# Four layers of attention and feed-forward on one core: denominators from a column of ones, the division by query row, and a new order around it

### What does this kernel compute?

```
q = x @ Wq + bq ;  k = ctx @ Wk + bk ;  v = ctx @ Wv + bv        (16 heads of 8)
s = q k^T * scale  (+ bias or mask)
p = exp(s - max s) ;  o = (p @ v) / sum(p)      (layer 3: sum(p) + 1e-6)
out = o @ Wo + bo   (layer 3: no output projection)  ;  x = x + out
```

### What does the change do?

- The padded values carry a column of ones for each head. A head now owns a block of 16 columns: eight values, a one, seven zeros (`vpad` is set so once, in the setup). `values` (16 products as `numerators` before) gives numerators and denominator together, in two halves of 128 columns of `back`; `denominators` and `onesp` are gone. The weights' columns are reordered on the host so that heads fall where they are needed.
- What `values` leaves is turned: ScalarE copies 128x256 out of PSUM (`copy_values`), and TensorE multiplies both halves by a constant that picks 9 of 16 rows (`by_row`, two products with 72 columns). VectorE's `divide` then works on queries in rows: a reciprocal of 128x16, then one product of 128x128 into `o_sb`.
- For the output projection the result is turned back: a transposition on TensorE (`turn_out`, behind `less_max`) and a copy on ScalarE (`copy_out`, between the two exponentials). Stage 3 needs neither these nor its old transposition: `add_out` adds `o_sb` itself.
- Order: VectorE makes the values of `nxt` in place of `now`, and later in its step; `new_stats` stands ahead of the second maxima; TensorE has `turn_max` amid the score products, `project_v` ahead of `turn`, and new waits ahead of `values` and `project`; in a stage's opening the values are projected first.

The diff, cut to its core:

```
-        onesp = sb("onesp", [P, HG, HG * DH])
-        rec = sb("rec", [P, 2, P])
+        rec = sb("rec", [P, 2, NH])
+        pv_sb = qk[:, 0:2, P:3 * P]
+        o_sb = qk[:, 0:2, 3 * P:4 * P]
-        num_ps, den_ps, v_ps = (back[:, k * P:(k + 1) * P] for k in range(3))
+        v_ps = front[:, 2 * P:3 * P]
+        pv_ps, oT_ps, tr_ps = back[:, 0:2 * P], back[:, 0:P], back[:, 2 * P:2 * P + NH * (DH + 1)]
...
-                    turn_max(I)
                     for k in range(HG):
+                        if k == 2:
+                            turn_max(I)
...
-                def numerators(I):
+                def values(I):
...
-                def denominators(I):
-                    t, j = I
-                    for k in range(HG):
-                        for g in range(NG):
...
+                    for b in range(2):
+                        for k in range(2):
+                            for g in range(NG):
+                                of = slice(g * 32, g * 32 + 32)
+                                h = g * HG + 2 * b + k
+                                mm = pe.matmul(pv_ps[of, b * P:(b + 1) * P], vpad[0:nk, j, 2 * k + b, of],
+                                               ex[0:nk, j, h * P:(h + 1) * P], start=b == 0 and k == 0, stop=k == 1,
+                                               skip_group_check=True)
                     mm.then_inc(S["pv_ready"], 1)
 
+                def by_row(I):
+                    pe.wait_ge(S["pvs_ready"], nth("pvs_ready", s, num(I)))
+                    for b in range(2):
+                        mm = pe.matmul(tr_ps[:, b * 72:b * 72 + 72], pv_sb[:, j, b * P:(b + 1) * P], pick9,
+                                       start=True, stop=True)
+                    mm.then_inc(S["tr_ready"], 1)
+
+                def turn_out(I):
+                    pe.wait_ge(S["o_ready"], nth("o_ready", s, num(I)))
+                    pe.transpose(oT_ps, o_sb[:, j, :], ident).then_inc(S["oT_out"], 1)
+
                 def project_out(I):
-                    pe.wait_ge(S["o_ready"], nth("o_ready", s, num(I)))
-                    if s == 3:
-                        mm = pe.transpose(o_ps, oT[:, j, :], ident)
...
+                    pe.wait_ge(S["oT_ready"], nth("oT_ready", s, num(I)))
+                    pe.matmul(o_ps, oT[:, j, :], wm[:, 3, :], start=True, stop=True).then_inc(S["wo_ready"], 1)
...
+                def copy_out(I):
+                    act.wait_ge(S["oT_out"], nth("oT_out", s, num(I)))
+                    act.copy(oT[:, j, :], oT_ps).then_inc(S["oT_ready"], 1)
+
+                def copy_values(I):
+                    act.wait_ge(S["pv_ready"], nth("pv_ready", s, num(I)))
+                    act.copy(pv_sb[:, j, :], pv_ps).then_inc(S["pvs_ready"], 1)
...
                 def divide(I):
-                    dve.wait_ge(S["pv_ready"], nth("pv_ready", s, i))
+                    dve.wait_ge(S["tr_ready"], nth("tr_ready", s, i))
+                    by_head = tr_ps.rearrange("p (h e) -> p h e", e=DH + 1)
+                    den = by_head[:, :, DH]
...
                     dve.reciprocal(rec[:, j, :], den).then_inc(S["rec_ready"], 1)
-                    dve.tensor_tensor(oT[:, j, :], num_ps, rec[:, j, :], ALU.mult).then_inc(S["o_ready"], 1)
+                    dve.tensor_tensor(o_sb[:, j, :].rearrange("p (h e) -> p h e", e=DH), by_head[:, :, 0:DH],
+                                      bl(rec[:, j, :], DH), ALU.mult).then_inc(S["o_ready"], 1)
...
 def body(I, has):      (VectorE)
-                    if has(0):
-                        values_in(I)
                     if has(1):
                         maxima(nxt, (0, 1))
...
                     if has(1):
+                        if has(2):
+                            dve.wait_ge(S["xcT_ready"], nth("xcT_ready", s, num(I) + 2))
+                        if has(-1):
+                            dve.wait_ge(S["pv_ready"], nth("pv_ready", s, num(I) - 1))
+                        values_in(nxt)
+                    if has(-2):
+                        new_stats(done)
+                    if has(1):
                         maxima(nxt, (2, 3))
                         max_parts(nxt)
```

More of the change, by code:

```diff
@@ L598, in body @@
                         scores_by_key(now, not has(-1))
+                    if has(0):
                         less_max(now)
+                    if has(-2) and s != 3:
+                        turn_out(done)
                     if has(1):
                         scores_by_query(nxt, False, 0)
-                    if has(-2):
+                    if has(-2) and s != 3:
                         project_out(done)
-                    if has(2):
-                        turn(far)
                     if has(0):
@@ L917, in body @@
                         copy_max(I)
+                    if has(0):
                         exps(I, 0)
+                    if has(-2) and s != 3:
+                        copy_out(item(I, -2))
+                    if has(0):
                         exps(I, 1)
@@ L921, in body @@
                         copy_turned(item(I, 2))
+                    if has(-1):
+                        copy_values(item(I, -1))
                     if has(3):
```

100 lines of the change are left out of this document (57 added, 43 removed).

### Where does the old version spend its time?

How to read it: one execution, slowest core, us unless ns; L and a number is a source line. 1 busy time by engine, 2 the same in 40 slices (tenths; PEclk the granted TensorE clock), 3 DMA queues, 4 the chain that set the end, 5 groups by cost and what they waited for, 6 DMA issues and landing times.

```text
span 3618.6 us, 141723 instructions
## 1 busy us (share of the span) xinstructions
PE 3002.0 (83%) x56486; PEld 2095.1 (58%) x56487; DVE 2335.0 (65%) x6150; ACT 1443.2 (40%) x2942; POOL 762.8 (21%) x1063
## 2 busy tenths in 40 slices
PE   3999985899998998999997799992999994008994
PEld 2777764677773445777743566661677764006773
DVE  5777779677776776777743677777677776202223
ACT  3444444444443334444442344446344434002331
POOL 1333310333320000000001222220000003574553
PEclk9999995899999998999988899996899995558997
DMA  7233232222240000000000111112000001112214
GB/s 198 75 75 75 73 91 76 54 47 45 45 128 1 0 0 14 9 10 9 9 1 0 23 18 18 17 28 88 19 20 20 20 20 47 39 37 71 72 46 151
DMA packets 245531, 161.61 MB, mean 45 GB/s; under 512 B 102868, under 2 KB 219514, under 8 KB 244358
## 3 DMA queue, kind: packets, MB, share of 16 engines
q1 hardware_dynamic: 236166, 145.67, 15.4%
q0 software_dynamic: 9216, 13.88, 1.2%
HBM read 107.89 MB, written 56.82 MB: 46 GB/s over the span
## 4 chain that ended last, share of the span: by engine, by line
PE 76%; DVE 9%; issue 5%; POOL 4%; ACT 2%; SPq 2%; DMA 1%; ACTq 0%; DVEq 0%; POOLq 0%
PE ps L573 9%; PE ps L582 9%; PE ps L550 8%; PE ps L516 5%; PE ps L521 5%; PE ps L704 5%; PE ps L824 4%; PE ps L834 4%; PE ps L490 4%; PE ps L544 3%; PE ps L592 3%; POOL slots L1763 3%; PE ps L491 2%; PE ps L496 2%; DVE rec L1288 2%
## 5 line engine op out<-in xcount | busy, mean ns | idle before, releaser
L1257 DVE TENSOR_REDUCE negmax<-ps 128x4 f32<-128x480 f32 (+1 forms) x1280 | 787.4, 656 | 297.9 <-PE ps L521 297.9
L900 ACT ACTIVATE ex<-ps 120x1024 f32<-120x1024 f32 (+1 forms) x640 | 620.4, 1021 | 340.4 <-PE ps L560 340.4
L889 ACT ACTIVATE qk<-ps,qbias 128x128 f32<-128x128 f32 x320 | 117.6, 368 | 771.2 <-PE ps L491 771.2
L1707 POOL TENSOR_SCALAR ffb<-ffb 128x480 bf16<-128x480 int32 (+1 forms) x128 | 232.4, 1816 | 727.3 <-PE ps L560 605.9
L550 PE MATMUL ps<-qk 32*120 32x128 f32 (+1 forms) x10240 | 377.5, 285 | 0.6 <-issue 0.6
L573 PE MATMUL ps<-ex,vpad 120*32 120x128 f32 (+1 forms) x10240 | 347.1, 276 | 1.1 <-issue 1.1
L582 PE MATMUL ps<-ex,onesp 120*32 120x128 f32 (+1 forms) x10240 | 346.4, 276 | 0.0
L550 PEld LDWEIGHTS ps<-qk 32*120 32x120 f32 (+1 forms) x10240 | 314.3, 183 | 22.4 <-issue 0.7
L1237 DVE SCALAR_TENSOR_TENSOR qk<-ps,cols,cpack 128x480 f32<-128x480 f32 (+1 forms) x320 | 231.7, 724 | 128.8 <-ACT qk L889 127.2
L582 PEld LDWEIGHTS ps<-ex,onesp 120*32 120x32 f32 (+1 forms) x10240 | 261.4, 110 | 69.9 <-issue 69.8
L573 PEld LDWEIGHTS ps<-ex,vpad 120*32 120x32 f32 (+1 forms) x10240 | 260.7, 110 | 41.4 <-issue 1.6
(11 more groups left out here) (224 smaller groups left out, 5092.9 us busy)
## 6 DMA issues: line engine op xcount, KB each, us to landing
ffb<-b_dram SPq DMA_DIRECT2D x256, 90.0 KB, 2.2
ctx_sb<-in_ctx SPq DMA_DIRECT2D x256, 60.0 KB, 1.8
ffb<-in_mask SPq DMA_DIRECT2D x256, 60.0 KB, 2.0
slots<-xw SPq DMA_DIRECT2D x1, 10560.0 KB, 30.9
h_all<-slots SPq DMA_DIRECT2D x40, 264.0 KB, 2.8
z<-xw SPq DMA_DIRECT2D x1, 8192.0 KB, 24.9
b_dram<-bparts SPq DMA_DIRECT2D x64, 90.0 KB, 1.8
w_sb<-in_L_W SPq DMA_DIRECT2D x2, 2048.0 KB, 10.2
```

What stands on the lines that cost most here:

```text
L900: act.activation(ex[0:nk, j, c * 1024:(c + 1) * 1024], b_ps[c][0:nk, :], ACT.Exp).then_inc(S["e_ready"], 1)
L1257: dve.tensor_reduce(negmax[:, j, HG * g:HG * g + HG], a_ps[g % 2][:, 0:HG * nk].rearrange("p (a n) -> p a n", a=HG), AX.X, ALU.max, negate ...
L1707: pool.tensor_scalar(mask4[:, j, :, :].rearrange("p c n -> p (c n)"), raw[:, j, :, :].rearrange("p c n -> p (c n)"), 0.0, MASKED, ALU.is_e ...
```

### How fast was the old version?

| | |
|---|---|
| time, median of 3 runs | 3623.54 us (3618.13 to 3624.65) |
| the profiled execution | 3620.76 us |
| its span, first to last instruction | 3618.6 us |
| busy: TensorE, VectorE, ScalarE, GpSimd | 83%, 65%, 40%, 21% |
| chain of work that ended last: TensorE's share | 76% |

### What did the forecast say?

TensorE's list was taken to set an item's time in the attention stages, with a gap only in stage 3. Terms +23 - 80 + 4 = -53 us from 3620.76 gave 3568, as median 3571 us; range 3500 to 3650.

### What happened to the run time?

New time over old: 0.988, so faster.

The changed kernel takes **3578.76 us** (median of four runs, 3576.81 to 3630.62), the kernel before 3623.38 beside it: 44.6 us less, a ratio of 0.988 with a 95% interval of 0.986 to 0.990. One run of the four, at 3630.62 us with a granted clock of 0.853, stands apart from the others and is left out of the ratio. The prediction was 3571 us. The profiled execution took 3580.31 us, its span is 3578.5 (3618.6 before), and its mean granted clock is 0.905 (0.911 before).

A forecast was written before the change was run, and what follows sets the result against it.

The forecast's parts named there:

- The forecast case: Whole kernel: 3571 us, 1.5% faster, with the gain in stage 3; chance 0.72.
- Stages 0, 1, 2 and 4, +0.09 us an item, +23 us: Per item: +0.65 wait for `copy_out` behind the first exponential, -1.01 denominators, +0.45 `by_row`; 4 x 64 items.
- Stage 3, -1.25 us an item, -80 us: Item from 7.09 to 5.84 us: denominators, wait for VectorE's product, stall and transposition go, `by_row` comes.
- `by_row`, 0.45 us: TensorE, every item: four passes of 0.112 us each; low end 0.25 us, high end 0.77.
- What is late next: Three chains, (a) to (c), that come near to holding up TensorE, with 0.06 to 0.2 us to spare.
- Chain (a): Maxima: VectorE's 1.64 us from second half's end to `mparts_ready`, under 1.94 us of TensorE work from `project` to the turn.
- Chains (b) and (c): (b) Copy of the turned maxima, 0.06 us spare; (c) `project` waiting for `values_in`, with about 0.7 us over it.
- The ends, +4 us: Stage openings and last items: about +1 us each, +4 in all with stage 3's shorter tail.
- The clock: Granted clock stays at 1.00, with TensorE's busy share near 93% in stages 0, 1, 2 and 4.
- The rival: Clock falls to a mean grant of 0.90 because TensorE idles in four stages: +180 us, 3751; chance 0.03.
- The rival "TensorE stays full": Stages 0, 1, 2, 4: copy does not hold up the projection, -0.36 us an item, -92 us, 3456; chance 0.06.

The follow-up runs named there:

- the experiment with the short reciprocal: Kernel before, with the reciprocal of stage 3 over 16 of its 128 columns, the other columns left undivided; 3594.05 us in one execution.
- the third experiment: Changed kernel with the copy of the turned outputs behind both exponentials on ScalarE; 4243.15 us in one execution.
- the turn first: Changed kernel with the turn of the maxima back ahead of the score products; 3904.42 us in one execution, then 3654.42 us over four runs.
- both versions of the kernel before: Kernel before without the second pass (numerators divided by themselves), 3514.38 us; kernel before with stage 3's reciprocal over 16 of 128 columns, 3594.05 us.

### Why was the prediction right, term by term?

The forecast case came true, in its place and by its mechanism; its terms compare with the measurement as follows:

- **Stages 0, 1, 2 and 4, +0.09 us an item, +23 us.** Measured +13.8 us from first to last turn. The wait was right to the hundredth where it was worked out (1.68 us for 1.69 in stage 2), with its cause: ScalarE's order, shown by moving the copy there and away. The idle time ahead of the output projection is 0.24 us where 0.45 was said, because `turn_out` was put at 0.2 and holds up the scores by query by 0.39 (they start 0.73 us after `less_max`, before 0.34); inside the wait that costs nothing. The regular item there was put 0.08 too high (6.77 us for 6.85): the steps from the output projection to the values were taken as unshortened, but took 0.98 and 0.86 us in turn before and take 0.85 now. The late keys give back up to 0.05 of it. One sum for four stages was too coarse: over a stage it comes to +0.13 per item in stage 0, where the projection had started 0.97 us after `less_max` and not 1.04, -0.03 in stage 1, +0.03 in stage 2, +0.09 in stage 4. Stages 1 and 2 cannot be told from no change: the experiment with the short reciprocal left these four stages as they were before, and they differ from those by up to 2.6 us.
- **Stage 3, -1.25 us an item, -80 us.** Measured -67.2. The regular item was right (5.84 forecast, 5.88 measured), but its two halves were not, and that their errors cancel is luck: the stall was worth more than its 0.33 + 0.06 (0.62), the rest less than -1.01 - 0.30 + 0.45 = -0.86 (-0.59). Of the missing 13 us, 5 are a step that the prediction did not have: the return of VectorE's loop makes one item in four 0.36 us longer, 14 x 0.36 = 5. The rest lies in the first and last items and in 0.04 per regular item. The return was there before, but hidden, because the keys waited for ScalarE anyway (0.25 us in every item of stage 3).
- **`by_row`, 0.45 us.** 0.50 in place, 0.44 for four passes more. Right.
- **What is late next.** Chain (a) held, with no wait in steady state, and was as near as said: half of the score products, taken away again, made 0.32 us of wait per item. Chains (b) and (c) show no wait of TensorE's products. That VectorE's shorter queue concerns nobody but stage 3 was wrong: the turn of the outputs is a new reader of VectorE's product, and it sees each delay there that is longer than the wait for the copy.
- **The ends, +4 us.** Measured +13.3. No row stood behind the 1 us for each stage. The openings of stages 1 to 3 alone cost 1.0 to 1.4 us more each. The last items of stages 0 to 2 cost 2.3, 2.4 and 4.8 us more, and the granted clock in them is lower than before (0.88 to 0.76, 0.91 to 0.61, 0.89 to 0.58). Executions differ there: with the list of before, the experiment with the short reciprocal has 21.7 us at 0.64 at the end of stage 1, where the kernel before has 17.7 at 0.91. So how much of it is the longer list is not shown.
- **The clock.** 1.00 in the steady items of all five stages as forecast, 95% busy in stage 2 where 93% was said. The rival is nearer than its 0.03 suggests: one copy one place later in ScalarE's list (the third experiment) gave 0.67 to 0.82, and took 430 us more than its wait.
- **The rival "TensorE stays full", 3456 us.** It did not come true: the copy holds up the projection. Moving the copy away from ScalarE gets 67 of the 123 us down to it (3511).

In sum -53 was said and -44.6 measured, -40.1 between the two profiled executions. There the four stages lost 9 us less than said, stage 3 gained 13 less, and the ends cost 9 more; that the first cancels one of the others is luck. Of the order around the division only the place of the turn of the maxima was tested by itself; the rest of the new order was not.

### What carries over to other kernels?

A wait behind a long instruction in another engine's list could be priced to 0.01 us from the rows of before: start of that instruction, one of its kind, the copy, the release. Ask then which engine's list has room for the copy; here that was worth more (67 us) than the change itself (45). Work that is taken from the fullest engine is worth only what the next chain lets through (here one third, without the move of the turn), so measure that chain first, and move its reader, as the turn of the maxima was moved here.

### What was not expected of the hardware?

- A loop's return has a price of its own on the engine that returns: 0.40 us on VectorE with four items in a turn, 3.0 us with fourteen, 3.1 us on TensorE with eight; the long ones go with new loads of instructions (48 to 134, 91 to 443).
- After a stop of 3 us on TensorE the granted clock fell, for one to three items in stage 2 and longer in stage 3. With 1.29 us of idle time in every item it alternated between its levels; with 0.24 us (the change) and 0.32 us (the turn first) it stayed at 1.00.
- A stage can stay at the lower level for its whole length, 640 us, with TensorE busy all the time, in one execution of a program; in the next profiled execution it had the upper level, and the three others had the same mean clock (0.91) as that one. A single execution says little by itself: 3904 us here, and then 3654. The third experiment, the doubled `by_row`, both versions of the kernel before and the loop of eight on TensorE alone rest on one execution each; their argument is in the items' times, not in the total.
